# Softmax row sums of a cross attention: key tiles added on VectorE, four heads summed at once on TensorE, no fold

**Trace summary.** The page is one execution under the profiler, slowest core; times in us unless marked ns, Lnnn a source line. Parts: engine busy times, 40 slices in busy tenths (PEclk is TensorE's granted clock), DMA queues, the critical chain, the costliest instruction groups (busy, mean ns, idle before and its releaser), DMA issues. The chain is left out here.

```text
span 1122.5 us, 20924 instructions
## 1 busy us (share of the span) xinstructions
PE 998.5 (89%) x6998; PEld 776.7 (69%) x6998; DVE 602.5 (54%) x1782; ACT 536.4 (48%) x1019; POOL 344.5 (31%) x365
## 2 busy tenths in 40 slices
PE   1999999999999978788999999984599899899985
PEld 1766767676767745545899999974467677677764
DVE  4324263635454443467555555541367777766663
ACT  3544343443434232011566556641377677657762
POOL 1010003030303031413344444436765533621000
PEclk9999999999999998599999999995699999989997
DMA  7995000010001010162577777632211101100000
GB/s 235 103 267 199 1 20 33 25 53 6 34 5 39 1 38 6 63 224 66 178 216 211 217 209 210 207 115 61 72 39 39 55 22 51 42 19 19 0 10 19
DMA packets 79901, 96.24 MB, mean 86 GB/s; under 512 B 9024, under 2 KB 69872, under 8 KB 79840
## 3 DMA queue, kind: packets, MB, share of 16 engines
q1 hardware_dynamic: 62432, 68.60, 21.8%
q0 software_dynamic: 6144, 16.34, 4.6%
q10 hardware_dynamic: 11264, 10.49, 2.7%
HBM read 60.21 MB, written 35.64 MB: 85 GB/s over the span
## 5 line engine op out<-in xcount | busy, mean ns | idle before, releaser
L1894 ACT ACTIVATE area<-area,c_max_neg 128x256 f32<-128x256 f32 x256 | 116.5, 508 | 42.7 <-DVE c_max_neg L1821 41.3
L1821 DVE CUSTOM_DVE_ANT_0 area<-c_scores,rel_bias 128x256 f32<-128x256 f32 x256 | 97.6, 418 | 66.8 <-PE c_scores L2021 47.2
L823 ACT ACTIVATE a_probs<-a_scores 128x1024 f32<-128x1024 f32 x64 | 65.5, 1025 | 137.6 <-PE a_sums L962 137.1
L683 DVE TENSOR_SCALAR a_probs<-a_probs 128x1024 f32<-128x1024 f32 x64 | 44.4, 694 | 114.3 <-ACT a_probs L823 114.2
L2030 PE MATMUL c_turn<-ident,area 128*128 128x128 f32 x512 | 87.2, 295 | 5.9 <-ACT area L1894 5.0
L1428 PE MATMUL m_h<-m_xeT_hi,m_w_hi 128*128 128x320 f32 x256 | 80.0, 313 | 3.7 <-DVE m_xeT_lo L1288 3.7
L1161 POOL TENSOR_TENSOR m_w_lo<-m_w,m_w_hi 128x512 fp32r<-128x512 f32 x32 | 41.5, 1297 | 129.3 <-ACT m_w_hi L1315 127.8
L2030 PEld LDWEIGHTS c_turn<-ident,area 128*128 128x128 f32 x512 | 56.1, 145 | 35.1 <-issue 16.5
L1429 PE MATMUL m_h<-m_xeT_lo,m_w_hi 128*128 128x320 f32 x256 | 79.7, 311 | 0.0
L1430 PE MATMUL m_h<-m_xeT_hi,m_w_lo 128*128 128x320 f32 x256 | 79.7, 311 | 0.0
L366 POOL DMA_INDIRECT scratch_xe<-area,r_send_index x64 | 65.9, 1030 | 41.6 <-DVE r_send_index L334 24.2
(11 more groups left out here) (289 smaller groups left out, 2741.3 us busy)
## 6 DMA issues: line engine op xcount, KB each, us to landing
m_w<-in_L_ffn_w SPq DMA_DIRECT2D x96, 256.0 KB, 4.0
scratch_xe<-a_zeros SPq DMA_DIRECT2D x40, 256.0 KB, 3.4
m_xe<-scratch_xe SPq DMA_DIRECT2D x32, 256.0 KB, 2.6
scratch_oe<-m_oe ACTq DMA_DIRECT2D x32, 256.0 KB, 4.4
scratch_rel<-a_prep SPq DMA_DIRECT2D x1, 4088.0 KB, 43.2
rel_bias<-scratch_rel SPq DMA_DIRECT2D x1, 3072.0 KB, 12.6
x_all<-in_x SPq DMA_DIRECT2D x8, 256.0 KB, 3.3
a_cin<-in_ctx SPq DMA_DIRECT2D x8, 256.0 KB, 3.6
```

The costliest lines, as they stand in the source:

```text
L823: nc.scalar.activation(probs[:, g % 2], ps_scores[:, g % 2], ACT.Exp, scale=SC).then_inc(exp_ready, 1)
L1821: nc.vector.tensor_tensor_reduce(s_neg[:, h % 2, t, :], ps_scores[:, h % 2, t, :], rel_bias[:, h, (1 - t) * P:(1 - t) * P + S], 1.0, 3.0e3 ...
L1894: nc.scalar.activation(probs[:, h % 2, t, :], s_neg[:, h % 2, t, :], ACT.Exp, bias=max_neg[:, h % 2, t:t + 1], scale=-1.0).then_inc(probs_ ...
```

**Starting point.**

- median of three runs: 1123.02 us
- profiled execution: time, span: 1124.2 us, 1122.5 us
- TensorE matmul, whole span: 998.5 us, 89%
- VectorE, ScalarE, GpSimd, whole span: 54%, 48%, 31%
- 250 to 300 us (one batch and a bit of the first attention): TensorE, VectorE, ScalarE, GpSimd busy, of 50: 48.90, 25.51, 19.95, 11.19 us
- granted clock of TensorE there: 1.00
- 400 to 430, 430 to 460, 460 to 480 us (last batch): TensorE busy: 22.61, 25.25, 13.29 us
- granted clock of TensorE there: 0.83, 0.82, 0.67

**Task.**

```python
# 16 heads of 64, 256 queries and 256 keys in each of 8 batches
lat, ctx = layernorm(layernorm(x)), layernorm(ctx_1024)
q, k, v = lat @ Wq, ctx @ Wkv[:, :1024], ctx @ Wkv[:, 1024:]
attn = softmax(clip(q @ k.T * 64 ** -0.5, -11, 11))
x = x + tanh(g_xattn[0]) * ((attn @ v) @ Wo + bo)
x = x + tanh(g_ffn[0]) * moe(layernorm(x))       # 32 experts, top 4, capacity
...
```

**Patch.** VectorE adds the two key tiles of a pair of heads into a buffer (`add_tiles`, at the start of each slot). TensorE sums after every second slot, two pairs of heads at once (`sums`), so that the four strips hold four heads and no key tiles; the bank then holds every head's sum, with other partitions holding sums too so that no value is zero. The reciprocals are taken in the bank itself on all 128 partitions (`reciprocals`, in slot 0 of the next batch, behind the clip and ahead of the router's groups), and `pick`, now 128 rows high, spreads them. ScalarE's copy of the sums and the fold are gone. The statistics of a batch ahead (`front`, step 0) move from slot 2 to slot 4.

```diff
-        USES = (("ctx", 1, 0), ("lat", 1, 0), ("k0", 1, 0), ("fold", -1, 1), ("q0", 1, 1), ("r0", -1, 2), ...
+        USES = (("ctx", 1, 0), ("lat", 1, 0), ("k0", 1, 0), ("q0", 1, 1), ("r0", -1, 2), ...
@@ GpSimd
-                    if b + 2 < B and j in (2, 6):
-                        rstds(b + 2, j // 4)
+                    if b + 2 < B and j in (4, 6):
+                        rstds(b + 2, (j - 4) // 2)
@@ VectorE
-                elif name == "fold":
-                    dve.wait_ge(ready["late"], nth[name, b])
-                    nc.vector.reciprocal(rinv, bank[0:H0, 0:S]).then_inc(bank_free[k], 1)
-                    wait_emptied(dve, name, b)
-                    nc.vector.tensor_copy(rinv2[0], rinv).then_inc(rinv_ready, 1)
-                    dve.wait_ge(rinv_ready, 2 * b + 1)
-                    nc.vector.tensor_tensor(rinv2[1], rinv, rinv2[0].bitcast(F32), ALU.subtract).then_inc(rinv_ready, 1)
...
+            def add_tiles(g):
+                dve.wait_ge(clip_ready, g + 1)
+                dve.wait_ge(summed, g // 2)
+                nc.vector.tensor_tensor(both_tiles[:, g % 2], probs[:, g % 2, :, 0, :], probs[:, g % 2, :, 1, :], ALU.add).then_inc(added, 1)
+
+            def reciprocals(b):
+                dve.wait_ge(summed, TWOS * (b + 1))
+                nc.vector.reciprocal(row_sums, row_sums).then_inc(rinv_ready, 1)
+                dve.wait_ge(rinv_ready, 3 * b + 1)
+                nc.vector.tensor_copy(rinv2[0], row_sums).then_inc(rinv_ready, 1)
+                dve.wait_ge(rinv_ready, 3 * b + 2)
+                nc.vector.tensor_tensor(rinv2[1], row_sums, rinv2[0].bitcast(F32), ALU.subtract).then_inc(rinv_ready, 1)
@@ VectorE, slot
                 for j in range(PAIRS):
+                    add_tiles(PAIRS * b + j)
                     early = [(n, of) for n, of in uses_at(b, j) if n in ("ctx", "r0", "r1", "r2", "r3")]
                     for name, of in early:
                         take(name, of)
                     if j + 2 < PAIRS or not last:
                         clip(PAIRS * b + j + 2)
+                    if j == 0 and b >= 1:
+                        reciprocals(b - 1)
                     if j == 0 and b >= 2:
                         router.groups(b - 2)
...
-                    if j == 2 and b + 2 < B:
+                    if j == 4 and b + 2 < B:
                         front(b + 2, 0)
@@ ScalarE
             def exp(g):
                 act.wait_ge(scores_ready, g + 1)
                 act.wait_ge(pv_ready, max(g - 1, 0))
+                act.wait_ge(added, max(g - 1, 0))
...
-                if j == PAIRS - 1:
-                    if b == 0:
-                        act.wait_ge(rel_stored, 16)
-                    nc.scalar.copy(sums, row_sums).then_inc(o_out, 1)
@@ TensorE
-                elif name == "fold":
-                    pe.wait_ge(o_out, OUTS * (b + 1))
-                    nc.tensor.matmul(bank[0:H0, 0:S], fold[:].rearrange("p j h -> p (j h)"), sums, start=True, stop=True).then_inc(ready["late"], 1)
...
-                for h in range(2):
-                    for t in range(T):
-                        at = STRIP * (2 * h + t)
-                        ins = nc.tensor.matmul(row_sums[at:at + STRIP, :], ones_at[:, STRIP - 1 - j:2 * STRIP - 1 - j], probs[:, j % 2, h, t, :],
-                                               start=(j == 0), stop=(j == PAIRS - 1))
                 ins.then_inc(pv_ready, 1)
+
+            def sums(b, i):
+                pe.wait_ge(added, PAIRS * b + 2 * i + 2)
+                if i == 0:
+                    pe.wait_ge(rinv_ready, 3 * b)
+                for k in range(2):
+                    for h in range(2):
+                        at = STRIP * (2 * k + h)
+                        ins = nc.tensor.matmul(row_sums[at:at + STRIP, :], ones_at[:, TWOS - 1 - i:TWOS - 1 - i + STRIP], both_tiles[:, k, h, :],
+                                               start=(i == 0), stop=(i == TWOS - 1))
+                ins.then_inc(summed, 1)
@@ TensorE, slot
                     for name, of in uses_at(b, j):
                         if name != "ctx":
                             use(name, of)
+                    if j % 2:
+                        sums(b, j // 2)
```

More of the change, by code:

```diff
@@ L431, in xattn0 @@
     OWN = 6
-    OUTS = PAIRS + 1
+    OUTS = PAIRS
     LAST = B - 1
@@ L463, in xattn0 @@
         prep = sb("prep", [P, 4, S])
[L464 to L467, removed]
+        TWOS = PAIRS // 2
+        ones_at = sb("ones_at", [P, 2 * TWOS - 1 + STRIP - TWOS])
+        pick = sb("pick", [P, H0, D0], F32R)
+        rinv_parts = sb("rinv_parts", [P, 2, S], F32R)
         rel_in = sb("rel_in", [H1, WIDTH + 1])
@@ L477, in xattn0 @@
                   (qT1[:].rearrange("p m s -> p (m s)"), probs[:].rearrange("p a b t s -> p (a b t s)"), v1[:].rearrange("p t h d -> p (t h d)"))]
-        relpad = prep[0:H1, 0:2, :].rearrange("p m s -> p (m s)")[:, 0:4 * P - 1]
+        relpad = oT_own[1][0:H1, 0:2, :].rearrange("p m s -> p (m s)")[:, 0:4 * P - 1]
         bo_row = prep[:, 2, :]
         wg_rows = prep[0:E, 3, :]
-        sums = prep[:, 0, :]
-        rinv = prep[0:H0, 2, :]
+        both_tiles = prep[:].rearrange("p (k h) s -> p k h s", h=2)
         rinv2 = [rinv_parts[:, part, :] for part in range(2)]
@@ L515, in xattn0 @@
         o_out = sem("o_out")
+        added = sem("added")
+        summed = sem("summed")
         rinv_ready = sem("rinv_ready")
@@ L522, in xattn0 @@
         c_rows = ctx_in.rearrange("b (t p) d -> b p t d", p=P)
-        USES = (("ctx", 1, 0), ("lat", 1, 0), ("k0", 1, 0), ("fold", -1, 1), ("q0", 1, 1), ("r0", -1, 2), ("r1", -1, 2), ("k1", 1, 2),
+        USES = (("ctx", 1, 0), ("lat", 1, 0), ("k0", 1, 0), ("q0", 1, 1), ("r0", -1, 2), ("r1", -1, 2), ("k1", 1, 2),
                 ("r2", -1, 3), ("r3", -1, 3), ("q1", 1, 3), ("y0", -1, 4), ("k2", 1, 4), ("y1", -1, 5), ("q2", 1, 5), ("places", -2, 5),
                 ("k3", 1, 6), ("q3", 1, 6), ("v0", 1, 6), ("xf", -1, 6), ("v1", 1, 7), ("v2", 1, 7), ("v3", 1, 7), ("logits", -1, 7))
-        USES_LAST = (("fold", -1, 0), ("r0", -1, 1), ("r1", -1, 1), ("places", -2, 1), ("r2", -1, 2), ("r3", -1, 2), ("y0", -1, 3), ("y1", -1, 3),
+        USES_LAST = (("r0", -1, 1), ("r1", -1, 1), ("places", -2, 1), ("r2", -1, 2), ("r3", -1, 2), ("y0", -1, 3), ("y1", -1, 3),
                      ("xf", -1, 5), ("logits", -1, 5), ("places", -1, 7))
         FIRST = ("ctx", "lat", "q0", "k0", "q1", "k1", "q2", "k2", "q3", "k3", "v0", "v1", "v2", "v3")
-        LATE = ("fold", "r0", "r1", "r2", "r3", "y0", "y1")
+        LATE = ("r0", "r1", "r2", "r3", "y0", "y1")
         def uses_at(b, j):
@@ L703, in take @@
                     dve.wait_ge(ready["late"], nth[name, b])
+                    dve.wait_ge(o_out, OUTS * (b + 1))
                     o = (oT_late[:] if n == 3 else oT_own[b % 2][:, 2 * n:2 * n + 2, :]).rearrange("p m s -> p (m s)")
@@ L758, in _ @@
             dve.wait_ge(consts_ready, 5)
[L759 to L764, removed]
+            nc.vector.tensor_copy(pick[:].rearrange("p (r s) d -> p s r d", s=4),
+                                  ident[:].rearrange("p (s r) -> p s r", s=4)[:, :, 0:TWOS].unsqueeze(3).to_broadcast([P, 4, TWOS, D0])).then_inc(tables_ready, 1)
+            nc.vector.memset(ones_at[:], 1.0).then_inc(tables_ready, 1)
+            dve.wait_ge(tables_ready, 2)
+            nc.vector.memset(ones_at[:, 0:TWOS - 1], 0.0).then_inc(tables_ready, 1)
+            nc.vector.memset(ones_at[:, TWOS:2 * TWOS - 1], 0.0).then_inc(tables_ready, 1)
             dve.wait_ge(gates_ready, 1)
@@ L784, in _ @@
                 slot(b)
+            reciprocals(LAST)
             with_bias(LAST)
@@ L827, in outputs @@
                 o = oT_late[:, j - OWN, :] if j >= OWN else oT_own[b % 2][:, j, :]
+                if (b, j) == (1, 0):
+                    act.wait_ge(rel_stored, 16)
                 nc.scalar.copy(o, pair_o).then_inc(o_out, 1)
-                if j == PAIRS - 1:
-                    if b == 0:
-                        act.wait_ge(rel_stored, 16)
-                    nc.scalar.copy(sums, row_sums).then_inc(o_out, 1)
             def slot(b):
@@ L902, in use @@
                     ins.then_inc(ready["projection"], 1)
-                elif name == "fold":
-                    pe.wait_ge(o_out, OUTS * (b + 1))
-                    nc.tensor.matmul(bank[0:H0, 0:S], fold[:].rearrange("p j h -> p (j h)"), sums, start=True, stop=True).then_inc(ready["late"], 1)
                 elif name[0] == "r":
-                    pe.wait_ge(rinv_ready, 2 * (b + 1))
+                    pe.wait_ge(rinv_ready, 3 * (b + 1))
                     for i in range(2):
@@ L956, in values @@
                     for h in range(2):
-                        nc.tensor.matmul(pair_o[h * D0:(h + 1) * D0, :], v_heads[b % 2][:, t, 2 * j + h, :], probs[:, j % 2, h, t, :],
+                        ins = nc.tensor.matmul(pair_o[h * D0:(h + 1) * D0, :], v_heads[b % 2][:, t, 2 * j + h, :], probs[:, j % 2, h, t, :],
```

(9 more changed lines are left out.)

**Effect.** New time over old: 1.0136, so slower.

The changed kernel takes 1143.97 us (median of six runs, 1139.36 to 1148.12), the kernel before 1123.11 us beside it: ratio 1.0136, 95% interval 1.0097 to 1.0175 (the two medians by themselves stand at 1.019). Run again later it gave 1146.92 us against 1125.67 us, ratio 1.0200 (1.0149 to 1.0251). It is slower, and 1143.97 us lies above the range that I gave (1108 to 1137).

A forecast was written before the change was run, and what follows sets the result against it. TensorE was taken as the bound where the change acts. Five batches losing 4.5 us against 6.3 us gained in batches 0, 1 and the last gave about -2 us: 1122 us, range 1108 to 1137.

The forecast's parts named there:

- TensorE is the bound in the first attention: Where the change acts, TensorE is nearly always busy at the full granted clock, while VectorE is about half busy.
- The first two batches: Batches 0 and 1 of the first attention were to gain 1.7 and 2.1 us.
- The wait in slot 0 for the low part of the context: TensorE already waits 0.49 us there for VectorE; taking the sums out of slot 0 only lengthens that wait.
- a wait of 2.8 us before the q projection: TensorE waits some 2.8 us for the low part of the latents, starting q at 258.8 instead of 256.79 us.
- The last batch: It gains about 2.5 us, since its 7.31 us wait for the reciprocals becomes a wait for the router's places.
- about +0.9 us in each of the five batches: Per batch with groups in slot 0: 2.0 us lost at q, 0.6 for later sums, 3 x 0.57 regained.
- the sum of -2 us: Over all batches: +4.5 us from the five batches, -6.3 us from batches 0, 1 and the last.
- the adds fit VectorE's idle time: VectorE's adds of key tiles, 0.6 us each, were to fit its idle time elsewhere.
- the strongest way to the slower side: The new 2.8 us waits pull TensorE's granted clock down, at 3 to 4 us each: time near 1138 us.

**Why the prediction was wrong.**

**The main cause.** The change puts a reciprocal and the two operations that split it into a high and a low part (2.6 us) on VectorE ahead of the router's groups (2.6 us) and of the low part of the latents (what is left of them beside the high part), which TensorE needs for the q projection. In five batches TensorE waits 3.0 to 3.4 us for it, and its granted clock then falls behind several of these waits. With the groups alone moved behind the low part, the expert layers, which follow the first attention, start at 474.5 instead of 494.2 us, and the kernel takes 0.9962 of the time before (interval 0.9929 to 0.9995) instead of 1.0136. The kernel before, with only such a delay (2.3 us) put in at the same place, starts them 9.7 us late and takes 1.0062 (1.0030 to 1.0094). So it is VectorE's order that takes back the whole gain and more; the work that VectorE got, with the groups out of the way, costs less than TensorE saves.

**Which steps held.** TensorE is the bound in the first attention, and its matmul time fell, from 998.5 to 985.4 us in all. The first two batches, where no groups run, gained 1.7 and 1.6 us, where I had 1.7 and 2.1. The wait in slot 0 for the low part of the context grew, as said, from 0.49 to 1.06 us. I forecast a wait of 2.8 us before the q projection; 3.01 us were measured in that batch. The last batch was to gain 2.5 us: it gained 2.2 with the groups moved or with the long waits filled, but in the changed kernel's own two traces it came out 0.3 us longer and 0.6 us shorter, with the granted clock there at 0.71 and 0.74 and not at 0.80.

**The step that failed first: "about +0.9 us in each of the five batches", and with it the sum of -2 us.** The five batches together were to lose 4.5 us and lost 17.4 (14.7 in the second trace); 9.6 of these stay when the clock is kept full. The step held one wait too few. ScalarE's exponentials now wait for the adds; in slot 6 the add stands behind 1.7 us of normalisation work on VectorE, the exponential is late, the copy of k3 behind it too, and TensorE waits 0.87 us for that copy. I had said that the adds fit VectorE's idle time, which is true, and not asked who waits for them. With TensorE kept busy in the long wait, so that the clock is full, a batch takes 55.3 us instead of 53.3: +2.0 us, not +0.9. With the groups moved, and besides the one add moved ahead of that work, this wait is gone and the expert layers start 6.3 us earlier than with the groups moved alone; in the times (1122.71 against 1124.58 us) the difference is within the noise.

**The second: the clock.** That the new waits might pull it down stood in the prediction as the strongest way to the slower side, near 1138 us, and I put the likeliest case without it. It did happen, at less a time than I had priced: a batch in which the clock fell takes 57.0 us, one in which it didn't 55.4, so 1.6 us and not 3 to 4. That 1138 us is nearer to the result is therefore in part luck: it has the clock too dear, and lacks the wait for k3 and the later part below. The trace of before showed a fall behind a wait of 7.31 us, and no wait of about 3 us in a stretch that is busy otherwise, so I had no row to size it by. Measured: behind waits of 3.0 to 3.4 us it fell in two to four of five batches (four traces with these waits), behind waits of 1.7 us in none of four, behind one of 2.0 us it fell. Filling the wait with other matmuls won 6.1 to 9.7 us by the start of the expert layers (484.5 against 490.6 and 494.2 us). The Trainium skill, "TensorE: Matmul & The Clock Gate", Part 1, says that a hardware monitor sets the clock by how busy the engine has been recently; the two levels in the trace (scores of 1.14 and of 1.96 us) agree, and the run with the filled wait, at a granted clock of 1.00 from 90 to 375 us, shows that here it is the idle time that does it.

**The third was not in the prediction at all: code that the change doesn't touch.** The second attention is a loop of three turns. In every trace with the change VectorE stops for 3.4 to 3.9 us at both of its jumps back with nothing to wait for, TensorE 4.0 to 4.8 us behind it, and one instruction queue has 35 or 36 packets instead of 23 or 24. TensorE's program made longer, by 68 and by 136 matmuls, left that as it was. The kernel before, given as many VectorE instructions ahead of the loop as the change adds (64, but on one element each, and waits that are long met), shows the same stops (3.94 and 3.69 us), 35 packets, and a ratio of 1.0054 (1.0013 to 1.0096). So a longer VectorE program ahead of the loop is enough to bring the stops. What they cost is known roughly. TensorE waits 4.79 and 4.63 us at the two places in the changed kernel and 1.63 and 1.55 us, for loads, in the kernel before, so 6.2 us are new; the stretch from the first to the last scores of the second attention takes 307.0 us or more in every trace with the stops and 303.4 or less in every one without; and the padded kernel loses 6 us in all (1.5 to 10.8), some of it perhaps by the clock ahead of the loop. That is some 4 to 6 us of the 15 to 23 (ratios 1.0136 and 1.0200) that the change costs. The Trainium skill, "Runtime: NRT & Kernel Launch", section "Instruction fetch mechanics", gives the rule: a taken branch whose target isn't in the part of the program that the engine holds waits for a fetch by DMA. The trace agrees with it, by the stops at both jumps back and the 12 packets more; that a fetch is what VectorE waits for is inferred from these two, no view names it. By the rule alone I could not have said on which side of the limit the changed program lies.

**What stays open.** The 13.9 us of the first attention come from 3.8 us less up to the start of batch 2, 17.4 more in batches 2 to 6 (9.6 of waits, 7.8 of clock) and 0.3 more in the last batch. Why the clock fell in some batches and not in others is not known: the start of the expert layers moved between 490.6 and 494.2 us for the same changed kernel, with the clock in the last two batches. And how far VectorE's program may grow before the stops come was not measured: the kernel with the delay alone has ten VectorE instructions and their waits more than before and no stops, those with 64 instructions and their waits more have them. Whether still more instructions would take the stops away again, because what counts is where the loop lies and not how long the program is, was not tried.

**What to carry to other kernels.**

Before moving work to an engine that is half idle, go along its fixed order from the place where the work is put: what stands behind it there, who waits for that, and by how much it was early. Here 2.6 us in front of a result that was ready 0.6 us before its use cost 19.7 us by the start of the expert layers, in a change that without this order gained 5.8. Then price the new wait twice, by itself and with the clock behind it, and look at loops further on in the program: here 64 instructions more on VectorE ahead of a loop brought a stop at each of its jumps back.

**What the runs showed of the hardware.**

- A reciprocal of 256 elements a partition takes 1.76 us on 128 partitions and 1.74 us on 16: taking it in the wide layout is free. The copy behind it takes 0.42 us from the bank on 128 partitions, 0.28 us before from SBUF on 16.
- Spreading the reciprocals with a matrix of 128 rows takes as long as with 16 rows: eight instructions in 1.21 us each time.
- TensorE's clock fell to 1.2 GHz behind waits of 3.0 to 3.4 us in 12 of 20 batches (four traces), and the same wait could end either way in two traces of one kernel (375 us: 1.2 GHz in one, 2.4 in the other).
- 64 more VectorE instructions ahead of a loop, with their waits, came with stops of VectorE of 3.4 to 3.9 us at each of its jumps back, in code that had not changed; ten more did not.
